# Where the expert work is placed: one slot in each of pairs 0 to 5, longer groups, and a table in two parts

## The chip, the cores and the metric

The kernel runs on one core of a Trainium2 chip. The metric is the device time of one execution in microseconds (us); lower is better. The core has a matmul engine (PE, TensorE; its weight loads are shown as PEld), a vector engine (DVE), an activation engine (ACT), GpSimd (POOL) and a queue that issues most transfers (SP). Each engine runs its own list of instructions in order, and semaphores order the lists against each other.

## The reference

One transformer block over 16 batches of 512 tokens, width 256, in float32:

```python
h = _layernorm(x) * (1 + ca) + sa
x = x + ga * _L0_attn_ref(h, ...)   # 16 heads of 16, rotary, causal softmax, projection
h = _layernorm(x) * (1 + cb) + sb
x = x + gb * _L0_ffn_ref(h, ...)    # 16 experts of inner width 128, 4 of them per token
# in the second part, for each token:
scores = sigmoid(h @ router_weight.T)     # 2 of 4 groups of experts, then the best 4 experts
out = sum over the 4 experts e of  w[e] * (silu(h @ w_gate[e].T) * (h @ w_up[e].T)) @ w_down[e].T
```

The scale and shift vectors (ca, sa, ga, cb, sb, gb) are one set per batch. Both kernels compute all of it.

## The kernel before

**Stages.** Batches go one after the other. A batch `b` has an attention stage of eight pairs of heads (`p` = 0 to 7) and a tail. In a pair, PE computes the score tiles of pair `p` (L568, for the exponentials of ACT, L964) and, up to pair 5, those of pair `p + 2` for their row maxima (L574, L578); DVE reduces them (L1205, L1208). After pairs 2, 4, 6 and at the end, `values` (L599) multiplies four heads' probabilities by V. POOL applies the causal mask to each head's probabilities after the exponentials (`mask_probs`, L1710 and L1713); `values` waits for the mask of its four heads. In pair 7 and in the tail the next batch's projections are made. The tail also holds the output projection, the second norm and the router.

**The expert work.** The 16 batches make four parts of four. The router of a batch gives each token's rows in a list sorted by expert (`sorted_x` in DRAM); POOL writes the tokens there by indirect transfers during pairs 0 to 3 of the next batch (`scatter`, L1733). When the last batch of a part is routed, a table tells which expert each 128-row tile belongs to. A part then has 40 units of expert work, here called slots (in the code "duos", of two tiles each). A slot `q` is spread over the engines: load of the rows (SP, L416, three slots ahead), transposes (L611), gate and up (L626), tanh (ACT), product (DVE, L1239 and L1246), transposes (L635), down (L644), store (SP, L426). In PE's list a slot is four pieces (`slot_piece`) that stand between the steps of a pair, or two in the tail. They work on slots `q - 1`, `q` and `q + 1`, so that no piece waits for the one in front of it.

**The plan.** `plan()` fixes in advance which slot stands where. The 40 slots of a part stand in the four batches of the next part: in the first of these batches one in pair 5 and two each in pairs 6 and 7, and five in the tail; in each of the others one in pairs 1 and 3, two in 6 and 7, four in the tail. The last slot of a part is finished by `part_end` at the end of the fourth batch's tail. The 40 slots of the last part run at the end, after all attention, and are not touched. A part's first rows are fetched by `part_begin` (SP: after `table_ready`, after all scatters, after the padding rows are written; PE and ACT: at the end of pair 4 of the first batch of the next part).

**The table.** `make_table(k)` (DVE, L1516 to L1544) stands at the end of the tail of a part's last batch. It has two products: the numbers of the tiles (`table_f`, turned to a row by PE, `table_rows` L694, and put into `table_i` by DVE, `table_out` L1552, in pairs 0 and 1) and the row of each token's output (`row_y`, from three operations on 128 x 1024 elements, L1536, L1541, L1542), which only the later gathers need. `fill_pads` (SP, L441) writes 16 blocks of padding rows at the start of the next batch.

**The combination.** From batch 8 on, each batch also combines an earlier one (`COMBINE`): POOL gathers the four expert outputs of each token of a 128-row tile (`gather`, L1749, in pairs 4 to 7), DVE weighs and adds them (`weigh`, L1254 and L1257, at the end of pairs 5, 6, 7 and in the tail), POOL multiplies by the gate and adds the residual (`add_stream`, L1760 and L1763). In POOL's list these stand between the masks:

```python
for p in range(PAIRS):
    if c is not None and p >= 6:
        add_stream(c, p - 6)
    for i in range(2):
        if b and p < TILES:
            scatter(b - 1, p, (2 * i, 2 * i + 1))
        if c is not None and p >= TILES:
            gather(c, p - TILES, (2 * i, 2 * i + 1))
        mask_probs(b, 2 * p + i)
```

## Time and profile before

| | |
|---|---|
| median of 3 runs | 2565.16 us (2560.26 to 2568.47) |
| the profiled execution's own time | 2569.07 us |
| its span, from first to last instruction | 2567.0 us |
| mean granted clock of PE | 0.832 of 2.4 GHz |

All rows further down are from the one profiled execution. A "pair" is read as the time from the first L568 matmul of one pair to that of the next: there are 1024 of them, 64 a batch and 8 a pair, so the 64·b + 8·p-th begins pair p of batch b. The attention stage ends, for this, where the first L790 transpose of the batch starts. A PEclk of 1.00 is 2.4 GHz, 0.50 is 1.2 GHz, and what lies between is a mean over a stretch that has both.

### The profile page before, as it was taken

The page shows a single profiled execution, that of the slowest core. Times are in us where ns is not written, and L with a number is a line of the kernel's source. Part 1 is how long each engine was busy: PE and PEld are TensorE (multiplying, and loading weights), DVE is VectorE, ACT ScalarE, POOL GpSimd, SP SyncE. Part 2 cuts the span into 40 slices and gives each one's busy share as a digit, 9 for nine tenths or more (in the row PEclk, how much of TensorE's full clock was granted, in tenths as well). Part 3 has the DMA queues.
Part 4 walks back from the last instruction along what each step waited for, and adds up shares of the span by engine and source line. Part 5 has one row for each costly group of instructions (what it writes and reads, how often), then busy time and mean ns, then how long its engine had stood idle before and what let it go on. Part 6 is the DMA issues. An engine that isn't in the chain of part 4 may idle for free. (4 is left out here: it accounts for less than half of the span.)

```text
span 2567.0 us, 37907 instructions
## 1 busy us (share of the span) xinstructions
PE 2139.5 (83%) x11408; PEld 1343.4 (52%) x11408; DVE 1415.4 (55%) x3538; ACT 1010.9 (39%) x2036; POOL 925.5 (36%) x1306
## 2 busy tenths in 40 slices
PE   6888888879989899989898998989899989758810
PEld 3454545445646465655656564646556565546600
DVE  3555646465564746475656656575656566513322
ACT  2334343334445344434454453434444444224400
POOL 1114142313141313125262525334252526244467
PEclk8676777778889898979889898969888898879955
DMA  5010111012121213134232323233232223356643
GB/s 182 1 37 31 36 38 34 33 51 82 47 90 54 91 50 99 42 97 122 83 100 78 99 73 113 73 111 114 93 101 79 89 73 110 95 164 193 193 123 114
DMA packets 172241, 223.89 MB, mean 87 GB/s; under 512 B 21872, under 2 KB 151552, under 8 KB 170512
## 3 DMA queue, kind: packets, MB, share of 16 engines
q1 hardware_dynamic: 147472, 154.33, 19.0%
q0 software_dynamic: 24576, 67.14, 8.5%
q8 instruction: 102, 1.67, 0.3%
q14 instruction: 91, 0.75, 0.1%
HBM read 129.03 MB, written 100.75 MB: 90 GB/s over the span
## 5 line engine op out<-in xcount | busy, mean ns | idle before, releaser
L964 ACT ACTIVATE probs<-ps_t 128x512 f32<-128x512 f32 (+1 forms) x768 | 398.1, 526 | 683.9 <-PE ps_t L568 676.8
L574 PE MATMUL ps_s<-KT,QT 64*128 64x256 f32 (+2 forms) x1024 | 463.2, 497 | 35.8 <-DVE mmax L1208 19.2
L568 PE MATMUL ps_t<-QT,KT 64*128 64x256 f32 (+2 forms) x1024 | 432.4, 469 | 68.6 <-DVE mmax L1208 43.6
L1208 DVE TENSOR_REDUCE mmax<-ps_s 128x1 f32<-128x512 f32 (+1 forms) x512 | 316.3, 620 | 157.7 <-PE ps_s L578 138.5
L1733 POOL DMA_INDIRECT sorted_x<-h_tok,place_u x256 | 252.2, 985 | 366.3 <-DVE place_u L1497 301.0
L626 PE MATMUL ps_m<-w_exp,hT 128*128 x1280 | 357.5, 416 | 13.2 <-issue 11.3
L568 PEld LDWEIGHTS ps_t<-QT,KT 64*128 64x128 f32 x1024 | 205.0, 223 | 262.7 <-issue 207.4
L1710 POOL TENSOR_SCALAR_AFFINE_SELECT probs<-probs 128x384 f32<-128x384 f32 x256 | 133.8, 523 | 534.8 <-ACT probs L964 533.7
L1239 DVE SCALAR_TENSOR_TENSOR gt<-gt,ps_m 128x256 f32<-128x256 f32 x160 | 67.0, 418 | 384.5 <-ACT gt L978 384.5
L1749 POOL DMA_INDIRECT yg<-sorted_y,row_y x256 | 246.5, 963 | 88.3 <-issue 56.9
L626 PEld LDWEIGHTS ps_m<-w_exp,hT 128*128 128x128 f32 x1280 | 237.7, 204 | 69.3 <-issue 43.0
L574 PEld LDWEIGHTS ps_s<-KT,QT 64*128 64x128 f32 x1024 | 215.6, 234 | 77.3 <-DVE mmax L1208 37.4
L578 PE MATMUL ps_s<-mask_h,idn_h 128*128 128x128 bf16 (+1 forms) x1024 | 237.3, 278 | 0.0
L1205 DVE TENSOR_REDUCE mmax<-ps_s 128x2 f32<-128x512 f32 x256 | 176.8, 691 | 102.1 <-PE ps_s L578 98.6
L1718 POOL TENSOR_TENSOR work<-work 128x512 f32<-128x512 f32 x64 | 87.1, 1361 | 397.1 <-DVE work L1360 397.1
L578 PEld LDWEIGHTS ps_s<-mask_h,idn_h 128*128 128x128 bf16 x1024 | 82.4, 102 | 206.7 <-issue 203.2
L599 PE MATMUL ps_o<-probs,V 128*17 128x512 f32 (+3 forms) x2048 | 184.2, 487 | 0.0
L779 PE MATMUL ps_t<-idn,OT 128*128 128x128 f32 x1024 | 157.1, 305 | 26.5 <-ACT QT L954 10.2
L644 PE MATMUL ps_y<-w_exp,aT 128*128 x640 | 175.6, 399 | 2.2 <-ACT aT L954 2.2
L779 PEld LDWEIGHTS ps_t<-idn,OT 128*128 128x128 f32 x1024 | 132.0, 157 | 45.7 <-issue 26.9
L978 ACT ACTIVATE gt<-ps_m 128x256 f32<-128x256 f32 x160 | 61.5, 385 | 192.5 <-PE ps_m L626 192.5
L541 PE MATMUL ps_s<-idn,mt 128*128 128x128 f32 x512 | 106.0, 345 | 33.3 <-DVE mt L1224 31.2
(173 smaller groups left out, 3003.8 us busy)
## 6 DMA issues: line engine op xcount, KB each, us to landing
xs<-sorted_x SPq DMA_DIRECT2D x320, 128.0 KB
sorted_y<-ye SPq DMA_DIRECT2D x160, 256.0 KB, 2.2
x_in<-x SPq DMA_DIRECT2D x16, 512.0 KB, 4.5
x<-x SPq DMA_DIRECT2D x16, 512.0 KB, 3.9
x_dram<-x SPq DMA_DIRECT2D x16, 512.0 KB, 5.3
sorted_x<-zeros SPq DMA_DIRECT2D x64, 128.0 KB
xc<-x_dram SPq DMA_DIRECT2D x64, 128.0 KB
y<-xc SPq DMA_DIRECT2D x64, 128.0 KB, 2.0
```

The lines of the kernel that those rows point to most:

```text
L568: t_last = mm(t_bank[:, at:at + SEQ - q0], KT[t_rows, t_pair, kt * P:(kt + 1) * P], QT[t_rows, t_pair, q0:SEQ], start=True, stop=True)
L574: mm(s_bank[:, at:at + n], QT[s_rows, p, qt * P:(qt + 1) * P], KT[s_rows, p, 0:n], start=True, stop=False, skip_group_check=True)
L578: ins = mm(s_bank[:, lo:hi], idn_h[:], mask_h[:, 0:n], start=False, stop=True, skip_group_check=True)
L599: ins = mm(ps_o[r0:r0 + HD + 1, kt * P:SEQ], V[:, kt, h, :], probs[:, h % PROB_BUFS, KT_AT[kt]:KT_AT[kt] + n], start=kt == 0, stop=kt == T ...
L626: ins = mm(ps_m[q % 2][:, j * GATE_UP:(j + 1) * GATE_UP], hT[:, q % 2, KC * j + c, :], w_exp[:, bass.ds(offsets[q, j] + c * GATE_UP, GATE_ ...
L644: ins = mm(ps_y[:, j * DIM:(j + 1) * DIM], aT[:, q % 2, j, :], w_exp[:, bass.ds(offsets[q, j] + KC * GATE_UP, DIM)], start=True, stop=True)
L779: ins = nc.tensor.transpose(bank[:, j * P:(j + 1) * P], src[:, 2 * p:2 * p + 2, :].rearrange("p h r -> p (h r)"), idn[:])
L964: nc.scalar.activation(probs[:, h % PROB_BUFS, at:at + n], ps_t[:, f % 2, 0:n], ACT.Exp, scale=SCALE)\
L1205: ins = nc.vector.tensor_reduce(mmax[:, h, 0:2], ps_s[:, f % 2, :].rearrange("p (t n) -> p t n", t=2), AX_X, ALU.max)
L1208: ins = nc.vector.tensor_reduce(mmax[:, h, qt:qt + 1], ps_s[:, f % 2, 0:(qt + 1) * P], AX_X, ALU.max)
L1733: po.indirect_dma_start(out=sorted_x[k % 2][:, :], out_offset=bass.IndirectOffsetOnAxis(ap=place_u[:, t, j:j + 1], axis=0), in_=h2_tok[:, ...
L1749: po.indirect_dma_start(out=yg[:, n % 2, j, :], out_offset=None, in_=sorted_y[k % 2][:, :], in_offset=bass.IndirectOffsetOnAxis(ap=row_y[: ...
```

## The change

The plan, the table and the place of the padding change; what is computed does not.

- A part's slots begin in pair 5 of the first batch after it, as before, but go on into pairs 0 to 3 of the first batch of the part after (36 to 39 of the first part stand in batch 8, for example). `part_end` moves there, to the end of pair 3, and the store of the last slot to pair 4 on SP. For the third part there is no such batch; its slots end in batch 15.
- One slot stands in each of pairs 0 to 5 where the part allows it, four in the tail (places 1, 3, 4, 7), a fifth (place 5) in the tails of batches 4, 8 and 12 to 15. Pairs 6 and 7 have none, except one in pair 6 of batch 12.
- The slots of batches 4 to 15, in pairs and tail: before 5+5, 6+4, 6+4, 6+4, three times over; after 1+5, 6+4, 6+4, 6+4, 5+5, 6+4, 6+4, 6+4, and four times 6+5. Both make 120.
- `make_table` becomes `tile_table`, at its old place, and `rows_table`, in pair 3 of the next batch, which holds the three wide operations.
- `fill_pads` moves on SP from the start of the batch to pair 1, `part_begin` on SP to pair 4. `part_begin` on PE and ACT stays.

```diff
...
@@ -65,30 +66,33 @@
 MAX_ROWS = MAX_TILES * P
 TAIL_SLOTS = 8
-TAIL_ORDER = (4, 1, 3, 7, 0, 5, 2, 6)
-IN_TAIL = 4
-PAIR_ORDER = (6, 7, 6, 7, 3, 1, 5, 4, 2, 0)
-FIRST_PAIR_ORDER = (6, 7, 6, 7, 5)
-PROLOGUE_PAIR = 4
+TAIL_PLACES = (4, 1, 7, 3)
+MORE_PLACES = (5,)
+BEGIN_PAIR = 4
+END_PAIR = 3
+SECOND_IN_PAIR = (7, 6)
 def plan():
     pair_slots, tail_slot, combines = {}, {}, {}
     for k in range(1, len(PARTS)):
-        q, n = FIRST_DUO[k - 1], PARTS[k]
-        for i in range(n):
-            b = PART_FIRST[k] + i
-            count = DUOS[k - 1] * (i + 1) // n - DUOS[k - 1] * i // n
-            order = FIRST_PAIR_ORDER if i == 0 else PAIR_ORDER
-            in_pairs = min(count - IN_TAIL, len(order))
-            assert 0 <= count - in_pairs <= TAIL_SLOTS
-            for p in sorted(order[:in_pairs]):
+        first, end, last = PART_FIRST[k], PART_FIRST[k] + PARTS[k], k + 1 == len(PARTS)
+        pairs = [(b, p) for b in range(first, end) for p in range(PAIRS) if b > first or p > BEGIN_PAIR]
+        if not last:
+            pairs += [(end, p) for p in range(END_PAIR + 1)]
+        wanted = [(b, p, 0) for b, p in pairs if p < PAIRS - 2]
+        wanted += [(b, PAIRS, u) for u in TAIL_PLACES for b in range(first, end)]
+        wanted += [(b, PAIRS, u) for u in MORE_PLACES for b in range(first, end)]
+        wanted += [(b, p, 0) for b, p in pairs if p >= PAIRS - 2]
+        wanted += [(b, p, 1) for p in SECOND_IN_PAIR for b in range(first, end)]
+        q = FIRST_DUO[k - 1]
+        for b, p, u in sorted(wanted[:DUOS[k - 1]]):
+            if p == PAIRS:
+                tail_slot[b, u] = q
+            else:
                 pair_slots.setdefault((b, p), []).append(q)
-                q += 1
-            for u in sorted(TAIL_ORDER[:count - in_pairs]):
-                tail_slot[b, u] = q
-                q += 1
+            q += 1
         assert q == FIRST_DUO[k]
     pending = list(range(BATCH))
     for b in range(PART_FIRST[2], BATCH):
...
@@ -442,7 +447,6 @@
             def part_begin(k):
-                fill_pads(k)
                 b = PART_FIRST[k] + PARTS[k]
                 sp.wait_ge(table_ready.sem, k + 1)
                 sp.wait_ge(scattered.sem, scattered.at(b, 0))
@@ -485,9 +489,14 @@
                     sp.wait_ge(ln2.sem, ln2.at(b, 0))
                 sp.dma_start(shifts[:], gate_rows(b, 3, 5)).then_inc(shifts_loaded.sem, 16)
                 k = PART_OF[b]
-                if k and b == PART_FIRST[k]:
-                    part_begin(k - 1)
+                first = k and b == PART_FIRST[k]
                 for p in range(PAIRS):
+                    if first and p == 1:
+                        fill_pads(k - 1)
+                    if first and p == BEGIN_PAIR:
+                        if k >= 2:
+                            store_rows(FIRST_DUO[k - 1] - 1)
+                        part_begin(k - 1)
                     if b in COMBINE and p in (4, 5):
                         load_residual(COMBINE[b], p - 4)
                     for q in PAIR_SLOTS.get((b, p), []):
@@ -500,12 +509,13 @@
                         slot(TAIL_SLOT[b, u])
                     if b in COMBINE and u in (2, 4):
                         store_out(COMBINE[b], 1 + u // 2)
-                if k and b == PART_FIRST[k] + PARTS[k] - 1:
+                if b == LAST:
                     store_rows(FIRST_DUO[k] - 1)
             for b in range(BATCH):
                 batch(b)
             store_x1(LAST)
+            fill_pads(len(PARTS) - 1)
             part_begin(len(PARTS) - 1)
             def left(s):
...
@@ -743,7 +753,9 @@
                         slot_b(slots[1])
                     if p == 0 and b and PART_OF[b] != PART_OF[b - 1]:
                         table_rows(PART_OF[b - 1])
-                    if p == PROLOGUE_PAIR and b and PART_OF[b] != PART_OF[b - 1]:
+                    if p == END_PAIR and PART_OF[b] >= 2 and PART_OF[b] != PART_OF[b - 1]:
+                        part_end(PART_OF[b] - 2)
+                    if p == BEGIN_PAIR and b and PART_OF[b] != PART_OF[b - 1]:
                         part_begin(PART_OF[b - 1])
                 if b < LAST:
                     qkv(b + 1, 0)
...
@@ -1305,6 +1317,8 @@
                     if p == 1 and b and PART_OF[b] != PART_OF[b - 1]:
                         table_out(PART_OF[b - 1])
+                    if p == 3 and b and PART_OF[b] != PART_OF[b - 1]:
+                        rows_table(PART_OF[b - 1])
                     if ahead:
                         row_max(b, p + 2, 0)
                     if p + 1 < PAIRS:
@@ -1496,28 +1510,23 @@
-            def make_table(k):
+            def table_step(k, i, ins):
+                ins.then_inc(table.sem, 1)
+                ve.wait_ge(table.sem, table.at(k, i))
+            def tile_table(k):
...
-                nth = PARTS[k] * TILES * TOP_K
-                hot = R[:, :, :].rearrange("p i n -> p (i n)")[:, 0:nth * EXPERTS].rearrange("p (n e) -> p n e", e=EXPERTS)
-                flat_e = expert_of[:, :, :].rearrange("p t k -> p (t k)")[:, 0:nth]
-                flat_p = place[:, :, :].rearrange("p t k -> p (t k)")[:, 0:nth]
-                flat_y = row_y[:, k % 2, :, :].rearrange("p t k -> p (t k)")[:, 0:nth]
                 which, before_, kth, row, used, skip = (tiny[:, i:i + 1] for i in range(6))
-                if k >= 2:
-                    ve.wait_ge(y_done.sem, FIRST_DUO[k - 1])
-                    gathers_done(ve, PART_FIRST[k - 1])
                 ve.wait_ge(router.sem, router.at(last, ROUTER_STEPS))
                 nc.vector.tensor_copy(fill_i[0:1, k % 2, :], ends[0:1, :]).then_inc(fill_known.sem, 1)
                 def step(i, ins):
-                    ins.then_inc(table.sem, 1)
-                    ve.wait_ge(table.sem, table.at(k, i))
+                    table_step(k, i, ins)
                 step(1, tt(n, ends, region0[:], ALU.subtract))
                 step(2, ts(a, n, 1.0 / P, (P - 1.0) / P - 0.5 + 0.5 / P, ALU.mult, ALU.add))
@@ -1531,17 +1540,35 @@
                 nc.vector.reduce_sum(which, past[:, 0:EXPERTS - 1], AX_X)
                 stt(out=a, in0=shift, scalar=float(P), in1=region0[:], op0=ALU.mult, op1=ALU.subtract)
                 step(8, tt(held, cum, past, ALU.mult))
-                nc.vector.tensor_reduce(before_, held[:, 0:EXPERTS - 1], AX_X, ALU.max)
                 nc.vector.tensor_copy(table_f[:, 0:1], which)
-                step(9, tt(hot, flat_e.unsqueeze(2).broadcast_to([P, nth, EXPERTS]),
-                           iota_e[:, :].unsqueeze(1).broadcast_to([P, nth, EXPERTS]), ALU.is_equal))
+                step(9, nc.vector.tensor_reduce(before_, held[:, 0:EXPERTS - 1], AX_X, ALU.max))
                 step(10, tt(kth, tile_n[:, 0:1], before_, ALU.subtract))
-                step(11, stt(out=row, in0=which, scalar=float(REGION // P), in1=kth, op0=ALU.mult, op1=ALU.add))
-                step(12, tt(table_f[:, 1:2], row, used, ALU.mult))
+                stt(out=row, in0=which, scalar=float(REGION // P), in1=kth, op0=ALU.mult, op1=ALU.add)\
+                    .then_inc(row_known.sem, 1)
+                ve.wait_ge(row_known.sem, k + 1)
+                step(11, tt(table_f[:, 1:2], row, used, ALU.mult))
+            def rows_table(k):
+                a = T[:, 1, :]
+                nth = PARTS[k] * TILES * TOP_K
+                hot = R[:, :, :].rearrange("p i n -> p (i n)")[:, 0:nth * EXPERTS].rearrange("p (n e) -> p n e", e=EXPERTS)
+                flat_e = expert_of[:, :, :].rearrange("p t k -> p (t k)")[:, 0:nth]
+                flat_p = place[:, :, :].rearrange("p t k -> p (t k)")[:, 0:nth]
+                flat_y = row_y[:, k % 2, :, :].rearrange("p t k -> p (t k)")[:, 0:nth]
+                if k >= 2:
+                    ve.wait_ge(y_done.sem, FIRST_DUO[k - 1])
+                    gathers_done(ve, PART_FIRST[k - 1])
+                def step(i, ins):
+                    table_step(k, i, ins)
+                step(12, tt(hot, flat_e.unsqueeze(2).broadcast_to([P, nth, EXPERTS]),
+                            iota_e[:, :].unsqueeze(1).broadcast_to([P, nth, EXPERTS]), ALU.is_equal))
                 step(13, tt(hot, hot, a.unsqueeze(1).broadcast_to([P, nth, EXPERTS]), ALU.mult))
                 step(14, nc.vector.reduce_sum(held_of(hot, nth).unsqueeze(2), hot, AX_X))
                 step(15, tt(flat_p, flat_p, held_of(hot, nth), ALU.add))
-                nc.vector.tensor_copy(flat_y, flat_p).then_inc(table.sem, TABLE_STEPS - 15)
+                nc.vector.tensor_copy(flat_y, flat_p).then_inc(table.sem, 1)
             def held_of(hot, nth):
                 return onehot[:, :, :, :].rearrange("p t k e -> p (t k e)")[:, 0:nth]
@@ -1549,6 +1576,8 @@
             def table_out(k):
                 ve.wait_ge(table_tr.sem, k + 1)
+                if k >= 2:
+                    ve.wait_ge(y_done.sem, FIRST_DUO[k - 1])
                 ts(table_i[0:1, k % 2, 0, :], ps_o[0:1, 0:MAX_TILES], float(EXPERT_W), None, ALU.mult)
                 ts(table_i[0:1, k % 2, 1, :], ps_o[0:1, P:P + MAX_TILES], float(P), None, ALU.mult).then_inc(table_ready.sem, 1)
...
@@ -1686,6 +1715,7 @@
                 attention(b)
                 tail(b)
             table_out(len(PARTS) - 1)
+            rows_table(len(PARTS) - 1)
             def left(s):
                 if 1 <= s <= LEFT_TILES:
```

What moves in the engines' lists, at three places. First DVE, at the end of batch 3's tail (the table of the first part) and on into pair 0 of batch 4. Before:

```order
L1535 COPY table_f<-tiny 128x1
L1536 TENSOR_TENSOR R<-expert_of,iota_e 128x1024
L1538 TENSOR_TENSOR tiny<-tile_n,tiny 128x1
L1539 SCALAR_TENSOR_TENSOR tiny<-tiny 128x1
L1540 TENSOR_TENSOR table_f<-tiny 128x1
L1541 TENSOR_TENSOR R<-R,T 128x1024
L1542 TENSOR_REDUCE onehot<-R 128x64
L1543 TENSOR_TENSOR place<-place,onehot 128x64
L1544 CAST row_y<-place 128x64
L1208 TENSOR_REDUCE mmax<-ps_s 128x1
L1231 TENSOR_TENSOR QT<-ps_s,QT 128x512
```

After, at the same place:

```order
L1543 COPY table_f<-tiny 128x1
L1544 TENSOR_REDUCE tiny<-T 128x1
L1545 TENSOR_TENSOR tiny<-tile_n,tiny 128x1
L1546 SCALAR_TENSOR_TENSOR tiny<-tiny 128x1
L1549 TENSOR_TENSOR table_f<-tiny 128x1
L1220 TENSOR_REDUCE mmax<-ps_s 128x1
L1243 TENSOR_TENSOR QT<-ps_s,QT 128x512
```

And after, between pair 2 and pair 3 of batch 4 (L1220, L1217, L1234, L1236, L1243 are L1208, L1205, L1222, L1224, L1231 of the kernel before):

```order
L1220 TENSOR_REDUCE mmax<-ps_s 128x1
L1234 TENSOR_SCALAR mt<-mmax 128x2x4
L1236 SCALAR_TENSOR_TENSOR mt<-mmax,mt 128x2x4
L1566 TENSOR_TENSOR R<-expert_of,iota_e 128x1024
L1568 TENSOR_TENSOR R<-R,T 128x1024
L1569 TENSOR_REDUCE onehot<-R 128x64
L1570 TENSOR_TENSOR place<-place,onehot 128x64
L1571 CAST row_y<-place 128x64
L1220 TENSOR_REDUCE mmax<-ps_s 128x1
L1243 TENSOR_TENSOR QT<-ps_s,QT 128x512
```

The operations on 1024 elements no longer stand ahead of the first maximum of pair 0, but ahead of the first one of pair 3.

Next PE, at the start of batch 5 (L578, L584, L588, L551, L645, L636 of the changed kernel are L568, L574, L578, L541, L635, L626 before). Before:

```order
L568 MATMUL ps_t<-QT,KT 128x512
L574 MATMUL ps_s<-KT,QT 128x512
L578 MATMUL ps_s<-mask_h,idn_h 128x128
L541 MATMUL ps_s<-idn,mt 128x128 x4
L568 MATMUL ps_t<-QT,KT 128x256
L574 MATMUL ps_s<-KT,QT 128x256
L568 MATMUL ps_t<-QT,KT 128x384
L574 MATMUL ps_s<-KT,QT 128x256
```

After:

```order
L578 MATMUL ps_t<-QT,KT 128x512
L584 MATMUL ps_s<-KT,QT 128x512
L588 MATMUL ps_s<-mask_h,idn_h 128x128
L645 MATMUL ps_m<-idn,gt 128x128 x2
L633 TENSOR_LOAD table_i
L633 ISA x2
L636 ISA
L636 MATMUL ps_m<-w_exp,hT 128x256
L636 ISA
L636 MATMUL ps_m<-w_exp,hT 128x256
L551 MATMUL ps_s<-idn,mt 128x128 x4
L578 MATMUL ps_t<-QT,KT 128x256
```

The two transposes of the slot before and half of its gate and up product stand between the first step of pair 0 and the transposes of the maxima.

Last SP, at the start of batch 8 (L475 to L486 before are L479 to L490 after; L441 is L446, L426 is L431, L416 is L421). Before:

```order
L470 DMA x_dram<-x 128x4x256
L480 DMA x<-x 128x4x256
L482 DMA gates<-gate_dram 128x2x256
L486 DMA shifts<-gate_dram 128x512
L440 TENSOR_LOAD fill_i
L440 ISA x2
L441 ISA
L441 DMA sorted_x<-zeros 16x2048
```

After:

```order
L421 DMA xs<-sorted_x 128x256
L420 TENSOR_LOAD table_i
L420 ISA x2
L421 ISA
L421 DMA xs<-sorted_x 128x256
L445 TENSOR_LOAD fill_i
L445 ISA x2
L446 ISA
L446 DMA sorted_x<-zeros 16x2048
```

The rows after begin with the last load of the slot of pair 0 (number 36). The padding now stands behind that slot, in one piece of 16 transfers as before, and the slots 37 to 39 stand behind it.

## Rows read from the trace of the kernel before

**Rows 1.** The page: busy time and share of each engine; granted clock in 40 slices

```profile
PE 2139.5 (83%) x11408; PEld 1343.4 (52%) x11408; DVE 1415.4 (55%) x3538; ACT 1010.9 (39%) x2036; POOL 925.5 (36%) x1306
...
PEclk8676777778889898979889898969888898879955
```

**Rows 2.** Windows of single pairs: length, then busy us (instructions) per engine, PEclk, DMA

```profile
341.30:346.80 5.50, 4.70 (x28) 2.52 (x28) 4.75 (x10) 3.06 (x6) 4.15 (x7) 1.00 0.13 48
...
611.20:619.60 8.40, 6.97 (x41) 4.19 (x41) 6.74 (x20) 4.19 (x9) 2.58 (x5) 1.00 0.11 31
...
711.40:718.90 7.50, 7.32 (x30) 3.60 (x30) 4.92 (x10) 3.13 (x6) 2.49 (x4) 0.50 0.52 179
...
718.90:728.60 9.70, 9.70 (x48) 6.28 (x48) 5.53 (x11) 4.46 (x10) 5.30 (x9) 0.76 0.16 56
...
728.60:736.80 8.20, 6.92 (x61) 3.12 (x60) 5.25 (x10) 3.94 (x9) 5.72 (x9) 1.00 0.45 146
...
736.80:744.60 7.80, 7.76 (x48) 5.03 (x48) 5.27 (x11) 4.31 (x9) 5.08 (x8) 1.00 0.16 54
```

**Rows 3.** Windows of pairs 6 and 7, batches 2, 5, 8, 9, 15

```profile
365.80:386.50 20.70, 17.57 (x101) 8.27 (x101) 4.19 (x11) 8.48 (x18) 5.10 (x11) 0.77 0.09 27
...
761.20:791.90 30.70, 29.90 (x174) 18.68 (x173) 7.66 (x19) 16.24 (x34) 5.10 (x11) 0.95 0.22 69
...
1182.40:1213.20 30.80, 30.69 (x184) 19.34 (x184) 14.47 (x32) 16.42 (x34) 17.00 (x25) 1.00 0.46 137
...
1322.20:1355.50 33.30, 32.52 (x173) 20.39 (x172) 14.28 (x31) 16.18 (x34) 16.87 (x24) 0.87 0.38 115
...
2168.80:2195.00 26.20, 25.04 (x158) 15.06 (x157) 10.91 (x25) 14.58 (x31) 17.04 (x25) 1.00 0.46 136
```

**Rows 4.** Windows of pairs 0 to 5: batches 5, 9, 15; batch 8 in two

```profile
711.40:761.20 49.80, 44.36 (x269) 24.09 (x269) 32.60 (x67) 22.80 (x46) 23.01 (x37) 0.84 0.25 84
...
1272.60:1322.20 49.60, 44.37 (x270) 23.88 (x269) 32.72 (x67) 22.82 (x46) 29.91 (x44) 0.84 0.33 104
...
2122.80:2168.80 46.00, 42.46 (x269) 23.20 (x269) 30.95 (x58) 22.73 (x46) 28.83 (x43) 0.89 0.31 100
...
1128.00:1140.50 12.50, 7.96 (x35) 3.86 (x34) 9.82 (x23) 3.75 (x7) 3.31 (x6) 0.64 0.66 218
...
1140.50:1182.40 41.90, 39.20 (x221) 18.92 (x221) 26.20 (x56) 17.59 (x35) 26.46 (x39) 0.72 0.45 133
```

**Rows 5.** Windows of two tails, batches 2 and 9

```profile
386.50:438.90 52.40, 43.47 (x200) 30.28 (x200) 34.84 (x105) 17.00 (x33) 7.82 (x9) 0.78 0.11 35
...
1355.50:1412.80 57.30, 51.23 (x272) 38.23 (x272) 40.06 (x117) 23.68 (x49) 11.40 (x13) 0.91 0.22 67
```

**Rows 6.** Timeline around the table of batch 7: start us, us, engine, line, operation

```profile
1128.71 1.22 DVE L1536 TENSOR_TENSOR R<-expert_of,iota_e 128x1024 f32<-128x1024 f32 x1
...
1130.54 1.22 DVE L1541 TENSOR_TENSOR R<-R,T 128x1024 f32<-128x1024 f32 x1
...
1131.80 1.22 DVE L1542 TENSOR_REDUCE onehot<-R 128x64 f32<-128x1024 f32 x1
...
1134.32 0.55 PE L568 MATMUL ps_t<-QT,KT 64*128 64x256 f32 x1 [4.50 <-DVE mmax L1208]
```

**Rows 7.** Timeline of POOL and PE at the end of batch 15's attention

```profile
2172.59 0.73 POOL L1760 TENSOR_TENSOR yg<-yg,gate_b 128x256 f32<-128x256 f32 x1 [1.80 <-DVE yg L1257]
...
2191.41 0.38 POOL L1713 TENSOR_SCALAR_AFFINE_SELECT probs<-probs 128x128 f32<-128x128 f32 x1
...
2191.83 2.35 PE L599 MATMUL ps_o<-probs,V 128*17 128x512 f32 x32
```

**Rows 8.** Timeline of SP at the start of batch 8

```profile
1137.18 20.98 SPq L441 DMA_DIRECT2D sorted_x<-zeros  x16
```

**Rows 9.** Timeline of POOL, two rotary sums in the tail of batch 5

```profile
803.69 1.65 POOL L1718 TENSOR_TENSOR work<-work 128x512 f32<-128x512 f32 x1 [8.34 <-DVE work L1360]
...
815.50 1.27 POOL L1718 TENSOR_TENSOR work<-work 128x512 f32<-128x512 f32 x1 [10.16 <-DVE work L1360]
```

22 lines of the change are left out of this document (12 added, 10 removed).

## The prediction

> **What bounds the kernel now.** I read the page first. PE is busy for 2139.5 of 2567.0 us, and its granted clock stands at 0.9 or more of full speed in under half of the slices [rows 1]: the kernel goes by PE wherever PE has the clock and the work, and loses time where it has not. Then I cut the attention stage into pairs and read, for each kind of pair, length, PE's busy time and clock together [rows 2]. The reader is to see four kinds. A pair without a slot at full clock takes 5.5 us, with PE busy for 4.70: the loop from score tile to row maximum and back sets it. With a slot it takes 7.8, PE busy for 7.76. With `values` and no slot it takes 8.2, PE busy for 6.92. Pair 0 runs at half clock throughout, 7.5 us with 7.32 busy. So a slot is 7.76 - 4.70 = 3.06 us of PE at full clock, and a single pair without one has 0.8 (odd) or 1.3 us (even) in which PE waits for nothing useful. Then pairs 6 and 7 together [rows 3]: 20.7 us without slots, 30.7 with four, PE busy for 29.9 of them. There the four slots are paid in full, 30.7 - 20.7 = 10.0 us. That is where the change takes them away.
>
> **The full batches without a combination (5, 6, 7).** After, pairs 0 to 5 hold one slot each, where before pairs 1 and 3 did.
> - Pairs 1 and 3 at full clock: 7.7 each (7.8 in [rows 2]).
> - Pairs 2 and 4: PE's 6.92 + 3.06 = 9.98; I take 10.1, against 8.2 before: +1.9 each. The bounds are 0 (all in waits) and 3.06.
> - Pair 5: with its (lighter, first) slot in batch 4 it takes 8.4, DVE busy for 6.74 because the next batch's first norm stands there [rows 2]. I take 8.7.
> - Pairs 0 and 1: the clock is at half all through pair 0 and comes back in pair 1 of batch 5, whose mean is 0.76 and which takes 9.7. PE did more in that pair than in the one before it: the slot. With a slot in pair 0 I expect the return one pair earlier: pair 0 at about 0.79, by the row of pair 1 (7.7 at 1.00, 9.7 at 0.76) some 9.6 us, and pair 1 at 7.7. Together 17.3, against 17.2. The bounds are 15.4 (full clock from the start) and 27 (both at half clock, 7.5 + 2 x 3.06 = 13.6 each).
> - The sum of pairs 0 to 5 is 9.6 + 7.7 + 10.1 + 7.7 + 10.1 + 8.7 = 53.9, against 49.8 [rows 4]: +4.1.
> - Pairs 6 and 7 fall to the row of batch 2, 30.7 to 20.7: -10.0. (In batch 6 they took 3 us more before; I leave that out.)
>
> Net -5.9, three times: **-17.7**.
>
> **The full batches with a combination (9, 10, 11, 13, 14).** Pairs 0 to 5 as above, 49.6 to 53.9: +4.3 [rows 4]. Pairs 6 and 7 take 33.3 before [rows 3], but here 20.7 is out of reach, because POOL is next. In batch 15 POOL needs 19.2 us from its first `add_stream` (2172.59) to the end of its last mask (2191.79); the last `values` starts at 2191.83, right behind that mask, and the stage ends 3.2 us later, at 2195.0 [rows 7, 3]. So POOL sets the end of that stage already before. After, without slots in the way, that list begins about 4.5 us into pair 6 (3.8 in batch 15, and the norm stands ahead here), is some 2 us shorter because the exponentials and sums it waited for come sooner, and ends with the same 3.2: 4.5 + 17.2 + 3.2 = 25. Bounds: 20.7 (POOL never late) and 33.3. PE now idles in pair 7 before `values`, so the tail may start at half clock. I put +1.2 on each of the seven tails behind such a stage (8 to 14): **+8.4** in all, with 0 and 3 us each as bounds, since tails have clocks from 0.78 to 0.91 [rows 5].
>
> Net of the stages: 25 - 33.3 + 4.3 = -4.0, five times: **-20.0**.
>
> **Batch 4.** Pairs 6 and 7 lose their four slots: **-10.0**. The table: the three wide operations take 1.22 us each, and with the two small ones behind them and the gaps 4.2 us of DVE; PE waits 4.50 us for the maxima behind them in batch 8 [rows 6]. Without them pair 0 is 4.2 shorter. In pair 3, where they go, DVE has 0.75 of 5.5 us free [rows 2], so they come back there nearly whole. I put the two at nothing.
>
> **Batches 8 and 12.** In pair 0 DVE's table falls by 4.2 us, and `part_end` (about 3 us of PE at half clock ahead of batch 8) is no longer in front of it; but DVE sets when pair 0 goes on, so only the 4.2 count, and the slot that now stands in pair 0 takes them again. Pairs 1 to 5: 41.9 before, of them only a part at full clock [rows 4]; after 8.0 + 10.1 + 12.0 (the wide operations, 5.3 + 4.2 of DVE, and `part_end`) + 8.7 + 8.3 = 47.1: +5.2. Pairs 6 and 7: 30.8 to 25: -5.8 [rows 3]. **-1.2** for both batches. Behind the padding, 20.98 us of SP's time [rows 8], stand the stores of slots 36 to 38. The results have two buffers and the loads for 37 to 39 are already out, so the first that needs a store is slot 38's result, late in pair 3, some 27 us after the padding starts: hidden by about 4 us, and worth at most 10 us a batch if it is not.
>
> **Batch 15.** 46.0 to 53.9 - 1.0 = 52.9 for pairs 0 to 5 [rows 4], 26.2 to 22 for the rest, since POOL's list starts sooner: **+2.7**. **Tails 13 to 15** get a fifth slot: (57.3 - 52.4) / 4 = 1.2 each [rows 5], **+3.7**. Other tails keep their number. The last part, after batch 15, keeps its order: the rows for it wait for POOL's scatters and for the same padding.
>
> **Sum.** -17.7 - 20.0 + 8.4 - 10.0 - 1.2 + 2.7 + 3.7 = -34.1 us. Against the profiled execution's own 2569.07 that is 2535.0; that execution is 3.9 above the median of the three, so I forecast 2565.2 - 34.1 = **2531 us**.
>
> **A rule on POOL.** A rotary sum of POOL takes 1.65 us in one place and 1.27 in another [rows 9]. The Trainium skill says on the page "SBUF — State Buffer", section "Who interferes with whom", that a DVE instruction with two SBUF inputs and a POOL instruction that reads SBUF block each other, because they share a read port. By that rule the weighing of DVE, which now falls beside POOL's masks and no longer beside its waits, would hold POOL up; the slow sum agrees with it. The price of this as a rival is worked out below, from the rows.
>
> **Rivals.**
> - *POOL's list gets longer still.* 12 instructions of POOL in pairs 6 and 7 read SBUF (eight for the masks, four in `add_stream`). If each meets DVE as the slow sum did, 12 x 0.38 = 4.6 us a stage, seven times, is +32: 2563. For it: the list is serial and decides these stages. Against it: DVE has little to do in pairs 6 and 7 (14.28 of 33.3 us). 0.12.
> - *POOL never decides.* Pairs 6 and 7 go to 20.7 in the seven batches 8 to 14 too, and the tails keep their clock: -7 x 4.3 - 8.4 = -38 more, 2493. For it: nothing but that POOL's exponentials come sooner than I think. Against it: batch 15's `values` waits for POOL even now. 0.08.
> - *The part boundaries stall.* SP's padding holds back stores or the first rows of the next part, 10 us in each of batches 8 and 12: 2551. 0.12.
> - *The clock does not come back in pair 0* (slower). If pairs 0 and 1 both run at half clock, they take 27.2 instead of 17.3: in the eleven batches 5 to 15 that makes +109, 2640; if only pair 0 does (13.6, and pair 1 as now 9.7) it is +6.0 each, +66, 2597. For it: half clock lies over pair 0 of every batch, and over pair 1 as well where no slot stands there. Against it: in pair 1 one slot was enough. From 34.1 / 11 = 3.1 us a batch on it makes the whole slower than before. 0.08.
> - *The plan moves nothing.* If slots cost their 3.06 us wherever they stand, the waits in pairs 0 to 5 are not filled: the change then gives only the 4.2 us of table and the clock of pairs 6 and 7, about 2560. 0.07.
>
> **Chances and range.** The forecast has 0.53, with a range of its own from 2515 to 2548. From 2503 to 2560 the range holds it, the boundary case, most of the last case and part of the first; it leaves out POOL never deciding, below, and the clock case, above. What this measurement can tell from no change is about 0.3%, 8 us, so faster means under 2557. Faster: 0.53 + 0.08 + 0.12 less 0.01 for a worse stall, and a third of the first and the last rival, 0.06: 0.78. Same: the rest of those two, 0.13. Slower: 0.08 and that 0.01, 0.09.
>
> **What the changed profile would show.** Pair 0 of batches 5 to 15 with a mean clock between 0.7 and 0.9; at 0.50 that step is wrong. Pairs 2 and 4 near 10 us, PE busy nearly all of it. In batches 5 to 7 pairs 6 and 7 near 20.7; in batches 9 to 14 near 25, with the last `values` starting right after POOL's last mask, and PE's wait put down to POOL's L1713 (another line number after). Pair 0 of batch 4 four us shorter and pair 3 four longer. Slots 38 and 39 without a wait for a store. The forecast fails most easily in the two places where no row shows the state after: the clock of pair 0, and what PE's idle time in pair 7 does to the tail.

## The result, and the profile after

| | before | after |
|---|---|---|
| median | 2566.8 us (4 runs, 2560.3 to 2568.6) | 2538.3 us (4 runs, 2528.6 to 2543.8) |
| ratio | | 0.9889, interval 0.9852 to 0.9926 |
| span of the profiled execution | 2567.0 us | 2539.2 us |
| mean granted clock | 0.832 | 0.845 |

The change gains 28.5 us by the medians and 27.8 by the spans; forecast were 34.1 us and a time of 2531. The interval of the ratio lies below 1, so the kernel is faster, by about 1.1%. The head of the page of after, its `values`, and the masks of POOL:

```profile
PE 2091.1 (82%) x11408; PEld 1316.2 (52%) x11408; DVE 1412.5 (56%) x3538; ACT 997.0 (39%) x2036; POOL 926.0 (36%) x1306
...
PEclk9676767777999999978989889989989889789955
...
L1740 POOL TENSOR_SCALAR_AFFINE_SELECT probs<-probs 128x384 f32<-128x384 f32 x256 | 133.8, 523 | 522.7 <-ACT probs L975 521.8
...
L609 PE MATMUL ps_o<-probs,V 128*17 128x512 f32 (+3 forms) x2048 | 193.0, 507 | 23.6 <-POOL probs L1743 23.6
```

PE is busy for 48 us less than before [rows 1] with the same work: that is the clock. 20 of them do not reach the span, as new waits stand beside them. The last line names one: PE now sits idle for 23.6 us in all in front of `values`, until POOL's masks are done; in the page of before this was 0.0. The 23.6 us are five waits, in batches 8 (0.6), 9 and 11 (5.8 each), 12 (4.0) and 15 (7.5). (L609, L578, L584, L636, L654 of after are L599, L568, L574, L626, L644 of before; L1740 and L1743 are L1710 and L1713.)

Windows of after, the pairs 0, 1, 5 and 6 with 7 of batch 5, pair 5 of batch 6, pair 3 of batch 8, and pairs 6 and 7 of batch 9 (length, busy us and instructions of each engine, PEclk, DMA):

```profile
695.90:705.20 9.30, 9.26 (x49) 6.13 (x48) 5.46 (x11) 4.41 (x9) 2.37 (x4) 0.81 0.39 129
705.20:712.90 7.70, 7.70 (x47) 4.85 (x46) 5.69 (x11) 4.66 (x11) 5.33 (x9) 1.00 0.42 135
741.40:754.10 12.70, 10.71 (x48) 6.32 (x47) 7.55 (x20) 5.26 (x12) 2.58 (x5) 0.73 0.14 42
754.10:771.00 16.90, 13.53 (x101) 6.78 (x100) 4.19 (x11) 8.43 (x18) 5.10 (x11) 1.00 0.10 32
873.60:883.30 9.70, 7.71 (x47) 4.85 (x46) 7.45 (x20) 4.64 (x11) 2.58 (x5) 1.00 0.19 57
1124.10:1141.30 17.20, 12.55 (x51) 7.35 (x50) 10.64 (x19) 5.16 (x12) 7.02 (x10) 0.70 0.41 122
1296.80:1321.70 24.90, 15.72 (x101) 7.16 (x100) 10.78 (x23) 8.52 (x18) 15.81 (x23) 0.86 0.28 85
```

The clock came back within pair 0 (0.81) and pair 1 ran at full speed. Pairs 6 and 7 of batch 5 are short. Pair 5 is not: same instructions in batches 5 and 6, PE idle for 2.0 us in both, but in batch 5 the clock fell, and the pair took 12.7 us instead of 9.7. Cut into pairs for every batch and added up by stage, the two traces give:

| stage | forecast | measured |
|---|---|---|
| batch 4, attention | -10.0 | -11.6 |
| batches 5 to 7, attention | -17.7 | -21.1 |
| batches 8 and 12, attention | -1.2 | +5.6 |
| batches 9, 10, 11, 13, 14, attention | -20.0 | -6.2 |
| batch 15, attention | +2.7 | +6.2 |
| tails 8 to 14, clock and fifth slots | +10.8 | +0.8 |
| the rest (start, other tails, end) | +1.3 | -1.5 |

**The wait in pair 5.** Timeline of batch 9 of after (start, us, engine, line, operation, in brackets the idle time and its releaser):

```profile
1282.63 1.08 PE L654 MATMUL ps_y<-w_exp,aT 128*128 x4
...
1285.49 1.39 DVE L1303 BATCH_NORM_STATS2 stats<-x_in 128x6 f32<-128x256 f32 x4
...
1287.03 0.38 DVE L1307 BATCH_NORM_AGGREGATE mv<-stats 128x2 f32<-128x6 f32 x4
1287.44 0.17 DVE L1310 TENSOR_SCALAR vare<-mv 128x4 f32<-128x4 f32 x1
1287.52 0.68 DVE L1220 TENSOR_REDUCE mmax<-ps_s 128x1 f32<-128x512 f32 x1
...
1288.35 0.35 PE L578 MATMUL ps_t<-QT,KT 64*128 64x256 f32 x1 [1.99 <-DVE mmax L1220]
...
1294.05 2.02 PE L654 MATMUL ps_y<-w_exp,aT 128*128 x4
```

The statistics of the next batch's norm take DVE 2.0 us, right ahead of the first row maximum of pair 5, and PE waits 1.99 us for that maximum. After it PE's clock falls to 1.2 GHz: the same four matmuls that took 1.08 us take 2.02.

**The wait in pair 3 of batch 8** is of the same kind, and twice as long:

```profile
1125.44 1.21 DVE L1566 TENSOR_TENSOR R<-expert_of,iota_e 128x1024 f32<-128x1024 f32 x1
...
1125.66 1.84 POOL L1763 DMA_INDIRECT sorted_x<-h_tok,place_u  x1 [0.17 <-issue]
...
1126.68 1.23 DVE L1568 TENSOR_TENSOR R<-R,T 128x1024 f32<-128x1024 f32 x1
1127.80 0.96 POOL L1763 DMA_INDIRECT sorted_x<-h_tok,place_u  x1 [0.30 <-issue]
1127.94 1.22 DVE L1569 TENSOR_REDUCE onehot<-R 128x64 f32<-128x1024 f32 x1
...
1130.39 0.55 PE L578 MATMUL ps_t<-QT,KT 64*128 64x256 f32 x1 [4.08 <-DVE mmax L1220]
```

**The end of POOL's list** in batch 9:

```profile
1313.48 0.95 POOL L1779 DMA_INDIRECT yg<-sorted_y,row_y  x1 [0.17 <-issue]
1314.73 0.95 POOL L1779 DMA_INDIRECT yg<-sorted_y,row_y  x1 [0.30 <-issue]
1315.69 0.53 POOL L1740 TENSOR_SCALAR_AFFINE_SELECT probs<-probs 128x384 f32<-128x384 f32 x1
1316.16 0.29 POOL L1743 TENSOR_SCALAR_AFFINE_SELECT probs<-probs 128x128 f32<-128x128 f32 x1
...
1316.51 4.40 PE L609 MATMUL ps_o<-probs,V 128*17 128x512 f32 x32 [5.77 <-POOL probs L1743]
```

`values` starts right behind the last mask, after 5.77 us of idle PE, and then runs at half clock: 4.40 us where it took 2.35 [rows 7]. (Batch 11 is the same; in batches 10, 13 and 14 PE does not wait here, see the part on the prediction.) In front of that mask stand two gathers that only the tail needs.

### The profile page after: what moved, and what is told of

The parts are those of the page before. It is cut to its first block and busy times, and to the rows that moved or that the text cites. A ratio compares the mean times of both kernels' runs of the same rounds, so it can differ in the third digit from the quotient of the medians.

```text
span 2539.2 us, 37906 instructions
## 1 busy us (share of the span) xinstructions
PE 2091.1 (82%) x11408; PEld 1316.2 (52%) x11408; DVE 1412.5 (56%) x3538; ACT 997.0 (39%) x2036; POOL 926.0 (36%) x1306
## 5 line engine op out<-in xcount | busy, mean ns | idle before, releaser
L584 PE MATMUL ps_s<-KT,QT 64*128 64x256 f32 (+2 forms) x1024 | 441.5, 474 | 37.9 <-DVE mmax L1220 17.3
L578 PE MATMUL ps_t<-QT,KT 64*128 64x256 f32 (+2 forms) x1024 | 403.3, 447 | 75.5 <-DVE mmax L1220 45.9
L1220 DVE TENSOR_REDUCE mmax<-ps_s 128x1 f32<-128x512 f32 (+1 forms) x512 | 316.2, 620 | 220.4 <-PE ps_s L588 208.0
L636 PE MATMUL ps_m<-w_exp,hT 128*128 x1280 | 346.6, 407 | 14.9 <-issue 12.3
L578 PEld LDWEIGHTS ps_t<-QT,KT 64*128 64x128 f32 x1024 | 195.7, 215 | 259.0 <-issue 202.3
L1740 POOL TENSOR_SCALAR_AFFINE_SELECT probs<-probs 128x384 f32<-128x384 f32 x256 | 133.8, 523 | 522.7 <-ACT probs L975 521.8
L636 PEld LDWEIGHTS ps_m<-w_exp,hT 128*128 128x128 f32 x1280 | 233.0, 200 | 67.6 <-issue 43.3
L584 PEld LDWEIGHTS ps_s<-KT,QT 64*128 64x128 f32 x1024 | 205.1, 223 | 79.3 <-DVE mmax L1220 36.0
L1217 DVE TENSOR_REDUCE mmax<-ps_s 128x2 f32<-128x512 f32 x256 | 176.8, 690 | 95.2 <-PE ps_s L588 91.3
L588 PE MATMUL ps_s<-mask_h,idn_h 128*128 128x128 bf16 (+1 forms) x1024 | 229.5, 269 | 0.0
L609 PE MATMUL ps_o<-probs,V 128*17 128x512 f32 (+3 forms) x2048 | 193.0, 507 | 23.6 <-POOL probs L1743 23.6
L654 PE MATMUL ps_y<-w_exp,aT 128*128 x640 | 180.2, 407 | 2.2 <-ACT aT L965 2.2
L588 PEld LDWEIGHTS ps_s<-mask_h,idn_h 128*128 128x128 bf16 x1024 | 81.3, 100 | 194.2 <-issue 190.7
L791 PE MATMUL ps_t<-idn,OT 128*128 128x128 f32 x1024 | 148.9, 294 | 22.1 <-ACT QT L965 10.6
L791 PEld LDWEIGHTS ps_t<-idn,OT 128*128 128x128 f32 x1024 | 126.2, 151 | 39.8 <-issue 25.3
L772 PE MATMUL ps_s<-w_qkv,probs 128*128 128x512 f32 x256 | 134.0, 649 | 6.4 <-ACT probs L1072 4.5
```

The source lines that it names most:

```text
L578: t_last = mm(t_bank[:, at:at + SEQ - q0], KT[t_rows, t_pair, kt * P:(kt + 1) * P], QT[t_rows, t_pair, q0:SEQ], start=True, stop=True)
L584: mm(s_bank[:, at:at + n], QT[s_rows, p, qt * P:(qt + 1) * P], KT[s_rows, p, 0:n], start=True, stop=False, skip_group_check=True)
L588: ins = mm(s_bank[:, lo:hi], idn_h[:], mask_h[:, 0:n], start=False, stop=True, skip_group_check=True)
L609: ins = mm(ps_o[r0:r0 + HD + 1, kt * P:SEQ], V[:, kt, h, :], probs[:, h % PROB_BUFS, KT_AT[kt]:KT_AT[kt] + n], start=kt == 0, stop=kt == T ...
L636: ins = mm(ps_m[q % 2][:, j * GATE_UP:(j + 1) * GATE_UP], hT[:, q % 2, KC * j + c, :], w_exp[:, bass.ds(offsets[q, j] + c * GATE_UP, GATE_ ...
L654: ins = mm(ps_y[:, j * DIM:(j + 1) * DIM], aT[:, q % 2, j, :], w_exp[:, bass.ds(offsets[q, j] + KC * GATE_UP, DIM)], start=True, stop=True)
```

## The experiments

In all of them the ratio is to the kernel before, measured beside it; after's own is 0.9889 (0.9852 to 0.9926). The kernel before had medians of 2560 to 2567 us in these series, so medians of different experiments can be compared to a few us only. Code is shown in cuts, marked by `...`.

**The table alone.** The plan of before with the table in two parts, `rows_table` in pair 3. (Since this plan still has the last slots of a part in its own batches, nothing else moves.)

```diff
 # DVE, tail of a part's last batch
-                    make_table(k)
+                    tile_table(k)
...
 # DVE, attention
+                    if p == 3 and b and PART_OF[b] != PART_OF[b - 1]:
+                        rows_table(PART_OF[b - 1])
```

> The old plan of slots with the table in two parts, the second part in pair 3. Theory A (the second part only moves DVE's 4.2 us from in front of pair 0 to in front of pair 3): pair 0 of batches 4, 8, 12 falls by 4.2 us, pair 3 grows by 4 to 5.5 us, total within 3 us of the kernel before, ratio 1.000. Theory B (PE's waiting in pair 3 costs nothing, so the 4.2 us of pair 0 are gained three times): -12 us, ratio 0.995.

Measured: ratio 1.0032 (1.0019 to 1.0046), 10 runs. Pair 0 of batch 8 took 8.4 us instead of 12.5, pair 3 took 11.1 instead of 6.4; the same in batches 4 (15.5 to 11.4, 5.6 to 11.0) and 12. In the windows A holds: the time moves from pair 0 to pair 3, and the two pairs of the three batches come out 3.2 us longer together. The total does not keep to A: it is 8 us above before by the ratio, where A had at most 3. Where the other 5 us are is not shown. The split by itself gains nothing.

**The plan alone.** After, with both parts of the table in the tail, one behind the other.

```diff
                     tile_table(k)
+                    rows_table(k)
...
-                    if p == 3 and b and PART_OF[b] != PART_OF[b - 1]:
-                        rows_table(PART_OF[b - 1])
```

> The new plan of slots with the table in one piece at the end of the tail. Theory A (the plan makes the whole gain of 28 us, and in batches 8 and 12 the table in pair 3 costs more than it saves, because PE waits 4.1 us there and then loses the clock with a slot and the part's end still to run): pair 3 of batches 8 and 12 near 11 instead of 17 us, pair 0 four us longer, total equal to the changed kernel or up to 6 us faster, 2532 to 2540. Theory B (the two-part table is part of the gain): 8 to 12 us slower than the changed kernel, 2548.

Measured: 0.9945 (0.9916 to 0.9975), 2544.4 us; its ten runs reach from 2532 to 2563. The interval lies below 1, so the plan alone gains. By the ratios it gives 14 of the 28 us, and the time lies nearer to B's 2548 than to A's 2532 to 2540; but the intervals of the two ratios overlap, so how much the split adds is open. The windows are A's (pair 3 of batches 8 and 12 took 11.2 and 10.3 us, pair 0 took 18.8) and show little of a difference. In batch 8 pairs 0, 3 and 4 add up to 40.1 us here and 39.0 in after, in batch 12 to 36.6 and 35.9: about a microsecond each. In batch 4 they add up to 32.1 and 32.2.

**The wide operations at the end of pair 6**, where no row maximum stands behind them.

```diff
-                    if p == 3 and b and PART_OF[b] != PART_OF[b - 1]:
-                        rows_table(PART_OF[b - 1])
...
                         weigh(COMBINE[b], p - 5)
+                    if p == 6 and b and PART_OF[b] != PART_OF[b - 1]:
+                        rows_table(PART_OF[b - 1])
```

> The changed kernel with the second part of the table at the end of pair 6 on DVE instead of the start of pair 3. Theory A (in pair 3 it makes PE wait 4.1 us and lose the clock; in pair 6 DVE has nothing that PE waits for): pair 3 of batches 8 and 12 falls from 17.0 to about 11, of batch 4 from 11.0 to 5.5, pairs 6 and 7 keep their length, total -15 to -17 us against the changed kernel, 2522. Theory B (pair 3 is long because of the end of the part and of the stores behind the padding, not of the table): -4 us each at most, 2534 or above.

Measured: 0.9885 (0.9858 to 0.9911), 2532.2 us: no difference from after that can be told, where A had 15 to 17 us. DVE's stall went, and pair 3 fell from 11.0 to 5.5 us in batch 4 and from 17.0 to 11.0 in batch 12, but only from 17.1 to 14.6 in batch 8. There another wait came out from behind it:

```profile
1128.62 0.60 ACT L965 ACTIVATE ye<-ps_y 128x512 f32<-128x512 f32 x1 [4.84 <-DMA sorted_y<-ye]
...
1129.91 2.07 PE L654 MATMUL ps_y<-w_exp,aT 128*128 x4 [4.81 <-ACT aT L965]
```

ACT may write a slot's result only when the store of an earlier one has left its buffer, and SP's stores stand behind the 16 padding transfers. ACT waited 4.84 us for that store, and PE 4.81 us for ACT. In batch 12 it was 2.0 us. This is a part of what B names. In after, ACT never waits for a store: DVE's stall of 4.08 us, and the half clock behind it, hold the slot back until the store is done. All kernels of this study that have the new plan and not the wide operations in pair 3 show the wait (2.3 and 1.4 us in the plan alone), and none of those with them there.

Pair 4, which had run at full clock in batches 8 and 12, now lost the clock. Windows of pairs 3 and 4 of batch 8 in this kernel:

```profile
1117.30:1131.90 14.60, 9.63 (x49) 5.84 (x48) 6.53 (x14) 4.92 (x12) 6.17 (x10) 0.90 0.44 145
1131.90:1142.20 10.30, 10.28 (x65) 4.37 (x64) 4.19 (x7) 4.13 (x8) 4.60 (x6) 0.64 0.40 121
```

10.3 us at 0.64, against 7.5 in after (in batch 12 10.1 at 0.66, against 7.5). And pairs 6 and 7 did not keep their length: 27.6 us for 24.0 in batch 8, 27.2 for 26.2 in batch 12. POOL's masks now run beside the wide operations there, and PE waits for the last of them:

```profile
1159.11 1.53 DVE L1566 TENSOR_TENSOR R<-expert_of,iota_e 128x1024 f32<-128x1024 f32 x1
...
1159.52 1.27 POOL L1743 TENSOR_SCALAR_AFFINE_SELECT probs<-probs 128x128 f32<-128x128 f32 x1
...
1173.19 2.55 PE L609 MATMUL ps_o<-probs,V 128*17 128x512 f32 x12 [6.44 <-POOL probs L1743]
```

The mask that takes 0.29 us elsewhere took 1.27. So the gain of the stall was taken back in three places: by the store behind it, by the clock one pair later, and by POOL in pairs 6 and 7.

**Pair 5's slot in pair 6.**

```diff
+SPARE_PAIRS = (5, 7)
...
-        wanted = [(b, p, 0) for b, p in pairs if p < PAIRS - 2]
+        wanted = [(b, p, 0) for b, p in pairs if p not in SPARE_PAIRS]
...
-        wanted += [(b, p, 0) for b, p in pairs if p >= PAIRS - 2]
+        wanted += [(b, p, 0) for b, p in pairs if p in SPARE_PAIRS]
```

> The changed kernel with the slot of pair 5 in pair 6 (batches 4 to 15, except 12). Theory A (pair 5 is long, 12.7 us in six batches, because DVE's norm of the next batch makes PE wait 2 us at its start, after which the clock is at half for the slot's matmuls): pair 5 falls to 8.3 to 8.7, pair 6 grows by 3.1 in batches 5 to 7 and by less in batches 9 to 14, where POOL sets the end of pair 7; total -15 to -25 us against the changed kernel. Theory B (a slot costs the same wherever it stands): no change, 2538.

Measured: 0.9904 (0.9882 to 0.9926), 2536.6 us: no gain, and A's numbers missed. Windows of pairs 5, 6 and 7 of batch 9:

```profile
1291.40:1300.90 9.50, 6.57 (x30) 3.25 (x29) 6.91 (x18) 3.52 (x8) 5.71 (x9) 0.70 0.31 97
1300.90:1311.90 11.00, 11.00 (x64) 6.33 (x63) 8.80 (x19) 4.56 (x10) 7.57 (x11) 0.79 0.18 51
1311.90:1326.40 14.50, 10.18 (x58) 4.79 (x57) 3.68 (x6) 5.64 (x12) 9.23 (x14) 0.88 0.41 125
```

Pair 5 is shorter (9.5 for 12.7), but its clock is still low, so it is not the slot that loses the clock. That leaves the wait, which the next run takes away. Now the slot is paid in pair 6, in part at half clock.

**The norm one pair later.** Its statistics go to the end of pair 5 and its application to the end of pair 6, on DVE; POOL's reciprocal root to pair 6. The slot stays.

```diff
-                        if p == 4:
+                        if p == 5:
                             norm1(b + 1, True)
-                        if p == 5:
+                        if p == 6:
                             norm1(b + 1, False)
```

> The changed kernel with the next batch's first norm one pair later (statistics at the end of pair 5, normalising at the end of pair 6 on DVE; POOL's inverse root in pair 6). Theory A (PE waits 2 us at the head of pair 5 for the statistics, and in six batches loses the clock over it): pair 5 of the full batches goes from 9.8 or 12.7 us to 7.8 at full clock, pair 6 stays at 7, nothing comes back later; total -15 to -30 us against the changed kernel. Theory B (the slot in pair 5 is dear by itself, the norm hides beside it): pair 5 stays above 9 us, total within 5 us.

Measured: 0.9835 (0.9818 to 0.9851), 2517.1 us, the first clear step beyond after. Pair 5 of batch 9 and of batch 5:

```profile
1280.70:1288.40 7.70, 7.70 (x47) 4.88 (x46) 5.69 (x11) 4.67 (x11) 5.00 (x8) 1.00 0.42 126
721.80:729.50 7.70, 7.70 (x47) 4.88 (x46) 5.68 (x11) 4.68 (x11) 1.53 (x4) 1.00 0.23 69
```

7.7 at 1.00, in all eight full batches: for pair 5 A holds. Its "nothing comes back later" does not: pair 6 took 8.6 us at 0.80 in five of the eight, and pair 7 lost the clock in batches 5 to 7 (14.3 to 14.4 us). The gain over after is 21 us by the medians and 14 by the ratios. Not all of it is pair 5 of the full batches: the attention stages of batches 0 to 3, which have no slots, sum to 270.0 us here, against 282.2 in after and 277 to 283 in the other kernels that leave the norm where it was.

**POOL's masks before the last gathers**, in pairs 6 and 7.

```diff
                     for i in range(2):
...
-                        if c is not None and p >= TILES:
+                        if c is not None and p >= TILES and (i == 0 or p < 6):
                             gather(c, p - TILES, (2 * i, 2 * i + 1))
                         mask_probs(b, 2 * p + i)
+                    if c is not None and p >= 6:
+                        gather(c, p - TILES, (2, 3))
```

> The changed kernel with POOL's last two gathers of pairs 6 and 7 behind the masks of the second head instead of in front of them. The same work in another order. Theory A (POOL's list sets the end of the attention stage in batches 8 to 15): the last mask comes 2.6 us earlier, pairs 6 and 7 go from 24 to 25 us to about 22, total -15 to -20 us against the changed kernel. Theory B (PE, or DVE's weighing, sets that end): pairs 6 and 7 keep 24 to 25 us, total unchanged.

Measured: 0.9857 (0.9841 to 0.9874), 2523.1 us. Pairs 6 and 7 of batch 9:

```profile
1281.80:1302.40 20.60, 15.16 (x102) 7.48 (x101) 10.83 (x23) 8.78 (x19) 15.66 (x24) 0.92 0.36 109
```

24.9 to 20.6; over the eight combining stages the two pairs sum to 180.3 us against 195.2. The last mask ends 1.1 to 2.5 us earlier (A had 2.6). So POOL's list does help to set these stages, as A says, but not all of them: batch 10 kept its 23.7 us, because PE was at half clock there and still at work when the mask was done. By the ratios the gain is 0.3% (8 us), and the interval overlaps that of after. The profiled execution took 2508 us, 15 less than the median of the six, so the windows show the mechanism and not the size of the gain.

**These three together** (rows at the end of pair 6, norm later, masks first).

> The changed kernel with the second part of the table at the end of pair 6, the norm one pair later and POOL's last two gathers behind the masks. If the three causes are separate, the gains add: about -10 -20 -17, some 2490 us. If the clock or POOL takes part of it back, 2500 to 2515.

Measured: 0.9704 (0.9682 to 0.9726), 2484.1 us: 54 us under after's median, where the three singly gave 6, 21 and 15; by the spans of the profiled executions it is 58, where they gave 9, 25 and 33. So whether the three together give more than their sum is not shown. One place where they help each other can be seen. With the norm later alone, pairs 6 and 7 of batches 9 to 11, 13 and 14 took 24.1 to 26.2 us, and PE waited 1.2 to 3.7 us for POOL's last mask in each; with the masks in front they take 22.1 to 23.0, without that wait. In batches 8 and 12 a new wait stands in pair 7, of 5.0 and 5.1 us: the wide operations now lie ahead of DVE's norm, which PE needs.

**No slot in pair 0**, one in pair 6 instead (not in batches 4, 8 and 12, where pair 6 stays as in after); the rest is after.

> The changed kernel without a slot in pair 0; pair 6 of the batches has it instead (5 to 7, 9 to 11, 13 to 15). Theory A (it is the slot in pair 0 that brings the clock back within pair 0): pair 0 has clock 0.50 and 7.5 us again, pair 1 clock 0.7 to 0.85 and 8.9 to 9.7 us, together about what they take with the slot (17). Theory B (the clock comes back in pair 0 for another reason, such as the fuller pairs before): pair 0 without a slot at a mean clock above 0.7, 6.5 us or less, pair 1 at 7.7.

Measured: 2542.2 us, a single run, so its windows count and not its time. Pairs 0 and 1 of batch 5:

```profile
691.80:699.40 7.60, 7.38 (x31) 3.69 (x30) 4.97 (x10) 3.15 (x6) 2.51 (x4) 0.50 0.45 155
699.40:708.20 8.80, 8.80 (x46) 5.73 (x46) 5.50 (x11) 4.37 (x10) 5.22 (x9) 0.84 0.17 61
```

Half clock throughout pair 0, and the return one pair later: the slot in pair 0 is what brings it back there. In length it is worth nothing, the two pairs take 16.3 to 17.8 us here and 16.8 to 17.9 with it; it holds a slot at no cost.

**The three, with pair 5's slot in pair 6 again.** The edit is that of the fourth experiment.

> The kernel with the three further changes (table's second part in pair 6, norm one pair later, gathers behind the masks), and the slot of pair 5 in pair 6. Theory A (in batches 5 to 7 pair 7 takes 14.4 us instead of 10.3 because PE has so little to do in pair 6 that it loses the clock): with a slot in pair 6 pair 7 falls to 10.6, pair 5 to 5.5, pair 6 grows to 10; -4 us a batch there, about -10 us in all. Theory B (where the slot stands does not matter to pair 7's clock): pair 7 stays at 14, pair 6 grows by what pair 5 loses, or more at half clock; 0 to +10 us.

Measured: 0.967 (0.9642 to 0.9697), 2475.4 us, the lowest time of the study: 3.3% under before and, by the ratios, 2.2% under after. Pairs 5, 6 and 7 of batch 5:

```profile
722.70:728.60 5.90, 4.63 (x29) 2.48 (x28) 5.04 (x9) 3.38 (x8) 1.54 (x4) 1.00 0.28 90
728.60:737.60 9.00, 9.00 (x64) 5.05 (x63) 5.79 (x21) 4.60 (x10) 2.71 (x5) 1.00 0.01 2
737.60:748.20 10.60, 8.59 (x59) 4.43 (x58) 1.29 (x2) 5.71 (x12) 3.57 (x7) 1.00 0.17 49
```

In this batch all three pairs keep the full clock, and in batches 5 to 7 pair 7 fell from 14.4 us to 10.6, as A says. In after the same move gained nothing. That it gains here, once the wait of pair 5 is gone, is likely and not settled: the median is 9 us lower than without it, but the intervals of the two ratios overlap.

**And in pair 7 instead of pair 6** (`SPARE_PAIRS = (5, 6)`).

> As the run before, but with the slot in pair 7. Theory A: the slot lies where the clock falls, so pair 7 takes 10.3 + 3.1 at full clock at best, 14.4 + 6 at half clock at worst; pair 5 falls to 5.5. In batches 8 to 15 POOL's list hides it. -5 to +10 us against the kernel with the three further changes. Theory B: -2.2 in pair 5 and +3.1 in pair 7 everywhere, +10 us.

Measured: 0.9689 (0.9657 to 0.9722), 2482.5 us. Pair 7 keeps the clock at 13.5 us in batches 5 to 7, but pair 6, now without a slot, loses it in two of these three (9.4 us at 0.64 and 0.62). From pair 6 it cannot be told apart: the intervals overlap.

## Why the prediction was right, and where it was not

The time, 2538, lies 7 us above the forecast and inside the range, and the sign and the main mechanism held. That it came so near is in part luck, as misses of both signs cancelled. By its own steps:

- **Pairs 0 to 4 of the full batches: right.** Pair 0 took 9.0 to 10.1 us at 0.73 to 0.83 (forecast 9.6 at about 0.79), pair 1 7.7 to 7.8, pairs 2 and 4 10.3 to 10.4 (10.1), pair 3 7.7 to 7.8. That a slot in pair 0 causes it, the kernel without one showed.
- **Pair 5: wrong.** "I take 8.7" came from the pair 5 of batch 4 before, which had a lighter slot. Measured are 12.6 to 12.9 at 0.71 to 0.74 in six of the eight full batches, 9.8 at 1.00 in the two others: 26 us more than forecast. The row used showed DVE busy for 6.74 of 8.4 us [rows 2], but I read it as a load and not as a wait in front of a maximum: with a full slot PE's idle 2 us came on top of 7.7, and in six batches the clock went as well. A row that the prediction does not have held the warning: pair 5 of batch 9 before, without any slot, already lost the clock there (the window under this point, with 0.72). Moving the norm gave 7.7 everywhere.

```profile
1313.50:1322.20 8.70, 6.30 (x29) 3.07 (x29) 6.48 (x18) 3.03 (x6) 5.51 (x8) 0.72 0.12 37
```

- **Pair 3 of batches 8 and 12: wrong in the same way.** The 12.0 forecast had the wide operations as a sum at full clock. It was 17.1 and 17.0 at 0.70, PE idle for 4.08 us and then running a slot and most of `part_end` at half clock. In batch 4 the same operations, with no slot behind them, cost 5.4 us there and gave back 4.1 in pair 0, about as expected. (Pair 0 of batch 8 took 14.4 us, of batch 12 11.4, where I had 12.5 for both.)
- **Pairs 6 and 7: too dear in batches 5 to 7**, 17.0 to 18.7 for 20.7, as they came at 0.9 to 1.00 where the row of batch 2 had 0.77 [rows 3]; that is 9.2 us for the good. The forecast had taken that row over with its low clock.
- **Pairs 6 and 7 with a combination: the length right, the reason only in part.** They took 23.2 to 24.9 us for 25. In batches 9 and 11 it is as forecast: `values` waits 5.8 us for POOL's last mask. In batches 10, 13 and 14 PE had lost the clock in pair 6 (0.62 to 0.65) and was still at work when the last mask ended; `values` started 0.4 to 0.9 us after it. There PE at half clock and POOL's list took nearly the same time, which is luck. In batches 8, 12 and 15 the two pairs took 24.0, 26.2 and 24.6 for 25 and 22. The reading behind the 25 was also weaker than it seemed. In batch 15 of before the last `values` started at 2191.83, right behind POOL's mask, but right behind PE's own work too, so these rows do not show that it waited for POOL, and the page of before has 0.0 us of idle time in front of `values`:

```profile
2190.77 1.03 PE L644 MATMUL ps_y<-w_exp,aT 128*128 x4
```

- **The tails: mis-sized.** Tails 8 to 14 sum to +0.8 us, where the forecast had +8.4 for a cold start and +2.4 for two fifth slots. Tail 11, now without `part_end`, is 3.3 us shorter; the other six sum to +4.1. With the forecast's 2.4 for the fifth slots, an estimate, the cold start comes to 1.7 us and not 8.4. `values` does start at half clock (4.40 us), but that lies in pair 7.
- So two misses in pairs 5 and 3 (about -26 and -10 us of gain) were mostly paid by pairs 6 and 7 and the tails (+14 and +10).

**The rivals.** *The part boundaries stall*: not in after, where no write of a slot's result by ACT waited for a store. But the margin of 4 us was not the one that was worked out. It came from DVE's stall in pair 3: in the kernels without that stall ACT waited 1.4 to 4.8 us for a store in batches 8 and 12. That is less than the 10 us a batch that the rival had. *The clock does not come back*: no. *POOL never decides*: no; in batches 9, 11, 12 and 15 PE waited 4.0 to 7.5 us for its last mask. In batch 9 that mask ended 19.6 us after pair 6 began, and `values` followed at once. *POOL's list gets longer*: no; I had 21.7 for that mask, and the wide masks take 523 ns each in the mean, as before. The rule of the Trainium skill ("SBUF — State Buffer", "Who interferes with whom") that was weighed there makes a mask slower while DVE runs an instruction with two inputs in SBUF. In after only 8 of the 256 wide masks ran beside the weighing's two-input operation, and two of these took 0.71 us: the trace agrees with the rule, but the engines seldom met. With the wide operations in pair 6 they did meet, and a mask of 0.29 us took 1.27. POOL's indirect transfers were slower too: in pair 3 of batches 4, 8 and 12 a scatter's issue took 1.84, 1.84 and 1.60 us while DVE compared and multiplied tables in SBUF, where most take 0.96 to 0.98. All six kernels with the wide operations in pair 3 show it. No run separates it from what else happens there. *The plan moves nothing*: no, the plan alone gave 0.9945.

**Still open.** Why pair 5 keeps the clock in some batches, with the same instructions. In four of the kernels that have slot and norm in that pair (after, the plan alone, the wide operations in pair 6, the masks first) there are 32 full batches. In 17 of them pair 0 was short, 8.8 to 9.3 us, and pair 5 took 12.6 to 12.9; in the other 15 pair 0 was longer, 9.8 to 10.3, and pair 5 took 9.8 or 9.9. None of the 32 breaks this. But the fifth such kernel, without a slot in pair 0, has it the other way round. There the clock came back in pair 1: in five batches pair 1 took 8.8 to 9.7 us and pair 5 9.8, in three pair 1 took 10.0 to 10.2 us and pair 5 12.6 or 12.7. So the time of the return and the later loss go together, but an early return does not always go with the loss; what ties them was not tried. Whether this is also why runs of one kernel spread, by 0.6% in after and by 1.2% in the plan alone and the masks first, is not shown.

## What to carry to other kernels

A wait of PE for another engine, in a stretch with matmuls behind it, can cost the idle time and then half speed for those matmuls: here 2 us of DVE work ahead of a row maximum cost about 5 us in a pair in six batches of eight, and 2 in the others. Before filling a stretch with PE work, look at what the other engines do at its head, and move that first. A stall can hide the next one: when DVE's left pair 3, a wait for a store stood behind it. And what a list of a helper engine has in front of an operation that the critical path waits for (gathers ahead of masks) is worth an order of its own.

## What the runs showed of the hardware that was not expected

- One slot more in pair 0 brings the granted clock back within that pair (mean 0.50 without, 0.73 to 0.83 with), so a slot there costs nothing in length.
- After an idle wait of 2 us PE ran at half clock in 6 of 8 batches and at full clock in 2; after one of 4 us in pair 3 in both batches that had one there beside a slot. Four matmuls: 1.08 us and 2.02 us.
- With the stall of 4 us in pair 3 taken away, pair 3 of batch 12 became 6.0 us shorter and pair 4 2.6 longer (7.5 at 1.00 to 10.1 at 0.66): a gain in the trace is only one once the next pairs are read too.
- Beside DVE's wide two-input operation in SBUF, a small mask of POOL took 1.27 us instead of 0.29, and a scatter's issue up to 1.84 us instead of 0.96.
